# Attention and mixture-of-experts block: GpSimd shifts the 512-column score tiles, the gated bias is added as three bf16 rows, and waits at two joints are narrowed

## What was changed

- In `attend`, GpSimd does the `shift` of the four 512-column units of each step, in order with its copy of V. VectorE does the six others, and each of these keeps its place behind the next unit's `maximum`. VectorE's `maximum` waits for GpSimd where it reuses a buffer, and TensorE's `turn` waits for whichever engine did the unit.
- The gated bias is split into three bf16 parts in the preparation and stored as three rows of 256; in `feed` it is added by a bf16 matmul of 3 by 512.
- The engines of `attend` no longer wait for all stores of Q and K before they begin, and those of `feed` no longer for all stores of the contexts. The last reciprocal of the softmax sums, its store and the loads that need it come later in the order.

```diff
@@ prepare
-        nc.vector.tensor_tensor(gabo[:, :], gate[:, 0, :], bo[:, :], ALU.mult).then_inc(gate_done, 1)
+        after(dve, nc.vector.tensor_tensor(gabo[:, 0, :], gate[:, 0, :], bo[:, :], ALU.mult), own)
+        for i in range(PARTS - 1):
+            after(dve, nc.vector.tensor_copy(parts[:, i, :], gabo[:, i % 2, :]), own)
+            after(dve, nc.vector.tensor_tensor(gabo[:, 1 - i % 2, :], gabo[:, i % 2, :], parts[:, i, :],
+                                               ALU.subtract), own)
+        nc.vector.tensor_copy(parts[:, PARTS - 1, :], gabo[:, 0, :]).then_inc(gate_done, 1)
@@ attend
+    LONG = [u for u in range(NU) if units[u][0][1] == T - 1]
+    ALL = list(range(NU))
+    SHORT = [u for u in ALL if u not in LONG]
@@ attend, gpsimd
-                ahead.projected(pool)
+                def shift(n, u):
+                    hold(pool, maxed, n * NU + (u + 1))
+                    slot_free(pool, turned, n, u)
+                    pool.sem_inc(held, 1)
+                    r = u % SLOTS
+                    nc.gpsimd.tensor_scalar(shifted[:, r, :], scaled[:, r, :], 0.0, top[:, r, 0:1], ALU.max,
+                                            ALU.subtract).then_inc(pooled, 1)
+
                 def step(n, s):
-                    values(n + 1, 1 - s)
+                    for u in LONG[:2]:
+                        shift(n, u)
+                    values(n, s)
+                    for u in LONG[2:]:
+                        shift(n, u)
@@ attend, vector
                 def maximum(n, u, g):
+                    if (u - SLOTS) % NU in LONG and (u >= SLOTS or not isinstance(n, int) or n):
+
+                        hold(dve, pooled, upto(LONG, n if u >= SLOTS else n - 1, (u - SLOTS) % NU))
                     hold(dve, scores, n * NU + (u + 1))
...
-                        if u:
+                        if u and u - 1 in SHORT:
                             shift(n, u - 1)
-                        elif prev:
+                        elif not u and prev:
                             shift(n - 1, NU - 1)
...
-                ahead.projected(dve)
@@ attend, tensor
-                    pe.wait_ge(relued, n * NU + (u + 1))
+                    pe.wait_ge(pooled if u in LONG else relued, upto(LONG if u in LONG else SHORT, n, u))
...
-                pe.wait_ge(consts, 5)
                 for u in range(LEAD):
                     score(0, 0, u)
+                pe.wait_ge(consts, 5)
@@ feed
-        gabo = kit.sb("gabo", [1, 2, D])
-        one = kit.sb("one", [1, P])
+        gabo = kit.sb("gabo", [PARTS, 2, D], BF16)
+        one = kit.sb("one", [PARTS, P], BF16)
@@ feed, sync, gpsimd, vector, scalar
-                ahead.attended(sp)
-                ahead.attended(pool)
-                ahead.attended(dve)
-                ahead.attended(act)
...
-                ahead.invert(nc, dve, 2)
...
+                def inverses(b, s):
+                    if isinstance(b, int) and b == 0:
+                        ahead.invert(nc, dve, 2)
@@ feed, tensor
                         nc.tensor.matmul(ao[s][m][:, :, :], one[:, :],
-                                         room(b, s, ahead.gabo, gabo[:, s, :]).unsqueeze(1).to_broadcast([1, 2, D]), start=True, stop=False)
+                                         (ahead.gabo[b][:, :] if isinstance(b, int) and b < 2 else gabo[:, s, :]).unsqueeze(1).to_broadcast([PARTS, 2, D]), start=True, stop=False)
```

More of the change, by code:

```diff
@@ L87, in __init__ @@
         self.Wo = X_all[:, 38:40, :]
-        self.gabo = [X_all[0:1, 40 + b, :] for b in range(2)]
-        self.last_row = 41
+        self.last_row = 39
         self.parts = [(0, 2), (2, B - 3), (B - 3, B)]
@@ L102, in sums @@
     def sums(self, kit):
+        self.gabo = [kit.sb(f"gabo{b}", [PARTS, D], BF16) for b in range(2)]
         self.den = kit.sb("den", [P, B, N // 8])
@@ L146, in load_ga @@
         sp.dma_start(ga, dram["rows"][b, 0:1, :].partition_broadcast(P)).then_inc(sem, 16)
-        sp.dma_start(gabo, dram["rows"][b, 4:5, :]).then_inc(sem, 16)
+        sp.dma_start(gabo, dram["gabo"][b]).then_inc(sem, 16)
     def load_num(self, sp, dram, b, sem, to):
@@ L152, in load_num, with load_inv @@
             sp.dma_start(to[:, k, :], heads[b, k * 8:(k + 1) * 8, 0:HD, :]).then_inc(sem, 16)
-    def load_inv(self, sp, dram, b, sem, to, first_two=False):
+    def load_inv(self, sp, dram, b, sem, to, parts=(1, 2)):
         inv_rows = dram["inv"].rearrange("b (h n) -> b h n", n=N)
-        for part in (0,) if first_two else (1, 2):
+        for part in parts:
             sp.wait_ge(self.inv_out[part], 16)
@@ L170, in first_feed_loads @@
         for b in range(2):
-            self.load_ga(sp, dram, b, self.ga_in[b], self.ga[b], self.gabo[b])
+            self.load_ga(sp, dram, b, self.ga_in[b], self.ga[b], self.gabo[b][:, :])
             sp.wait_ge(self.ctx_out[b], 16 * ((HQ - 1) * B // 2 + 1))
@@ L178, in first_feed_loads @@
         for b in range(2):
-            self.load_inv(sp, dram, b, self.num_in[b], self.inv[b], first_two=True)
+            self.load_inv(sp, dram, b, self.num_in[b], self.inv[b], parts=(0,))
         self.store_inv(sp, dram, 1)
@@ L218, in prepare @@
     inv = kit.sb("inv", [P, N])
+    gneg = inv[0:B, :].rearrange("p (c n) -> p c n", c=2)
     rate = kit.sb("rate", [P, WIDE])
@@ L221, in prepare @@
     mod2 = kit.sb("mod2", [B, 2, D])
-    gabo = kit.sb("gabo", [B, D])
+    gabo = kit.sb("gabo", [B, PARTS - 1, D])
+    parts = kit.sb("parts", [B, PARTS, D], BF16)
     g = kit.sb("g", [B, 2, D])
-    gneg = kit.sb("gneg", [B, 2, D])
     gsgn = kit.sb("gsgn", [B, 2, D])
@@ L273, in sync_store @@
         sp.dma_start(dram["rows"][:, 2:4, :], mod2[:, :, :]).then_inc(rows_out, 16)
-        sp.dma_start(dram["rows"][:, 4, :], gabo[:, :]).then_inc(rows_out, 16)
+        sp.dma_start(dram["gabo"], parts[:, :, :]).then_inc(rows_out, 16)
     def sync_end(sp):
@@ L704, in attend @@
         relued = kit.sem("relued")
+        pooled = kit.sem("pooled")
         turned = kit.sem("turned")
@@ L722, in slot_free, with upto @@
                 eng.wait_ge(sem, (n - 1) * NU + (u + NU - SLOTS + 1))
+        def upto(which, n, u):
+            return n * len(which) + sum(v <= u for v in which)
         def block(s, h, j, first, count):
@@ L779, in _ @@
                                         fill=0.0, base=0, channel_multiplier=1).then_inc(consts, 1)
-                values(0, 0)
                 step(0, 0)
+                step(1, 1)
                 last = STEPS - B + 3
-                pairs(pool, 1, last, step)
+                pairs(pool, 2, last, step)
                 for n in range(last, STEPS):
-                    if n < STEPS - 1:
-                        step(n, n % 2)
+                    step(n, n % 2)
                     ahead.load_sums(pool, dram, n - last)
@@ L1129, in load_num @@
                 def load_num(b, s):
+                    if isinstance(b, int) and b == 4:
+                        ahead.attended(sp)
                     if later(b, 4):
@@ L1133, in load_num, with load_inv @@
                     ahead.load_num(sp, dram, b, ld1[s], num[:, s, :, :])
-                def load_inv(b, s):
-                    ahead.load_inv(sp, dram, b, ld1[s], inv[:, s, :, :])
+                def load_inv(b, s, parts=(1, 2)):
+                    if isinstance(b, int) and b == 4:
+                        ahead.store_inv(sp, dram, 2)
+                    ahead.load_inv(sp, dram, b, ld1[s], inv[:, s, :, :], parts)
                 def broadcast(dst, src, sem):
@@ L1171, in _ @@
                     load_ga(b, b % 2)
-                ahead.store_inv(sp, dram, 2)
                 for b in range(2, 4):
-                    load_inv(b, b % 2)
+                    load_inv(b, b % 2, (1,))
                 steps(sp, step)
@@ L1182, in _ @@
             def _(pool):
-                for b in range(B - 3, B):
-                    ahead.load_sums(pool, dram, b)
-                ahead.attended(pool)
                 nc.gpsimd.memset(half[:, :], -0.5).then_inc(S["set_up"], 1)
@@ L1211, in send @@
                             in_=rows[:, s, c, t, :], in_offset=None).then_inc(sent[s], 16)
+                for b in range(B - 3, B):
+                    ahead.load_sums(pool, dram, b)
                 root(0, 0)
@@ L1368, in step @@
                         residual(b + 1, 1 - s)
+                    inverses(b, s)
                     if within(b):
@@ L1855, in program @@
         "rate": scratch("rate_d", [H, P, WIDE]),
-        "rows": scratch("rows_d", [B, 5, D]),
+        "rows": scratch("rows_d", [B, 4, D]),
+        "gabo": scratch("gabo_d", [B, PARTS, D], BF16),
         "hT": scratch("hT_d", [B, P, KD, N]),
```

## What the kernel has to compute

```python
mod = (silu(c) @ wmod).reshape(16, 6, 1, -1)          # sa, ca, ga, sb, cb, gb
ga = (2 * (ga >= 0) - 1) * maximum(abs(ga), 0.25)      # gb likewise
h = layernorm(x) * (1 + ca) + sa
# attention: per head q, k, v from h
scores = relu(q @ k.T) * R_hat                         # R_hat: a table by distance
scores = where(causal, -inf, scores)
attn = softmax(scores / sqrt(16))
x = x + ga * ((attn @ v) @ Wo + bo)
h = layernorm(x) * (1 + cb) + sb
x = x + gb * (two routed experts(h) + shared expert(h))
```

## The kernel as it stood

| what | us |
|---|---|
| median of 3 runs | 1549.42 (1546.75 to 1551.77) |
| the profiled execution's own time | 1550.13 |
| its span | 1548.4 |
| TensorE busy / VectorE busy / ScalarE busy / GpSimd busy | 1418.4 / 1227.4 / 739.5 / 426.4 |
| 205 to 916 us (711 us, inside `attend`): TensorE / VectorE / ScalarE / GpSimd busy | 689.76 / 702.98 / 409.96 / 36.53, granted clock 1.00 |
| 960 to 1100 us (140 us, inside `feed`): TensorE / VectorE busy | 131.25 / 116.94, granted clock 0.71 |
| first VectorE work of `feed` starts | 951.54, after 8.81 idle that ended with the landing of the last contexts |

### Its profile

One profiled execution on the slowest core, in us unless ns is written; L12 is line 12 of the kernel. 1 busy time (PEld: TensorE's weight loads), 2 busy tenths in 40 slices (PEclk: granted clock), 3 DMA queues, 4 the chain that ended last, 5 costly groups with the idle time before them and its releaser, 6 DMA issues. The chain is left out here.

```text
span 1548.4 us, 36217 instructions
## 1 busy us (share of the span) xinstructions
PE 1418.4 (92%) x9827; PEld 921.3 (59%) x9847; DVE 1227.4 (79%) x4456; ACT 739.5 (48%) x1720; POOL 426.4 (28%) x463
## 2 busy tenths in 40 slices
PE   7999989999999999999999996999993699969997
PEld 4566656666666666666666663666663455636665
DVE  4877769999999999999999996888885455514444
ACT  2344435655556565555556552333323477723322
POOL 2445420000000000000001011567766000067773
PEclk9999999999999999999999998677665899989998
DMA  5866553333433343333333354975653344455553
GB/s 169 281 201 200 176 158 100 89 90 95 116 102 88 95 114 93 97 88 101 89 94 94 91 157 126 241 263 197 227 173 115 116 143 144 132 151 157 164 173 93
DMA packets 165631, 216.44 MB, mean 140 GB/s; under 512 B 20160, under 2 KB 121424, under 8 KB 165584
## 3 DMA queue, kind: packets, MB, share of 16 engines
q1 hardware_dynamic: 122480, 167.63, 36.8%
q10 hardware_dynamic: 31920, 28.06, 5.4%
q0 software_dynamic: 11184, 20.20, 4.8%
HBM read 133.43 MB, written 85.28 MB: 141 GB/s over the span
## 5 line engine op out<-in xcount | busy, mean ns | idle before, releaser
L928 ACT ACTIVATE att_prob<-att_t 128x512 f32<-128x512 f32 (+3 forms) x1024 | 401.4, 438 | 308.7 <-PE att_t L860 305.1
L796 DVE CUSTOM_DVE_ANT_0 att_scaled<-att_s,table 128x512 f32<-128x512 f32 (+3 forms) x1024 | 472.8, 493 | 8.0 <-PE att_s L844 8.0
L857 PE MATMUL att_t<-ident,att_shifted 128*128 128x128 f32 x2560 | 419.1, 277 | 15.9 <-DVE att_shifted L807 15.2
L807 DVE TENSOR_SCALAR att_shifted<-att_scaled,att_top 128x512 f32<-128x512 f32 (+3 forms) x1024 | 363.6, 390 | 0.0
L857 PEld LDWEIGHTS att_t<-ident,att_shifted 128*128 128x128 f32 x2560 | 297.3, 141 | 78.0 <-issue 34.9
L844 PE MATMUL att_s<-K,Q 96*128 96x512 bf16 (+3 forms) x1024 | 247.8, 304 | 5.6 <-POOL att_identb L778 5.6
L860 PE MATMUL att_t<-att_future,att_identb 128*128 128x128 bf16 x1024 | 224.1, 219 | 0.0
L766 POOL COPY att_V<-X_all 128x256 f32 (+1 forms) x64 | 25.7, 403 | 680.3 <-PE att_o L873 680.3
L873 PE MATMUL att_o<-att_prob,att_V 128*32 128x512 f32 (+3 forms) x2048 | 190.3, 444 | 1.3 <-ACT att_ctxT L906 1.3
L1761 POOL DMA_INDIRECT merge_routed<-done_d,slot x128 | 127.4, 995 | 195.0 <-POOLq L1548 156.3
L1209 POOL DMA_INDIRECT region_d<-feed_rows,feed_place x128 | 143.1, 1118 | 69.2 <-issue 49.4
(11 more groups left out here) (162 smaller groups left out, 1721.9 us busy)
## 6 DMA issues: line engine op xcount, KB each, us to landing
ctx_d<-att_ctxT ACTq DMA_DIRECT2D x64, 256.0 KB, 2.0
q_d<-proj_part SPq DMA_DIRECT2D x32, 384.0 KB, 2.5
k_d<-proj_part SPq DMA_DIRECT2D x32, 384.0 KB, 2.8
Q<-q_d SPq DMA_DIRECT2D x64, 192.0 KB, 2.9
K<-k_d SPq DMA_DIRECT2D x64, 192.0 KB, 3.4
exp_rows<-region_d ACTq DMA_DIRECT2D x39, 256.0 KB, 2.8
done_d<-exp_y SPq DMA_DIRECT2D x39, 256.0 KB, 2.2
proj_x<-in_x SPq DMA_DIRECT2D x16, 512.0 KB, 5.0
```

Source lines behind the costliest of these rows:

```text
L796: last = nc.vector.tensor_tensor_reduce(scaled[:, r, c:c + w], s_ps[r][:, c:c + w], table[:, g, h, N - w:N], 1.0, 0.0, ALU.mult, ALU.max, ...
L807: last = nc.vector.tensor_scalar(shifted[:, r, c:c + w], scaled[:, r, c:c + w], 0.0, top[:, r, i:i + 1], ALU.max, ALU.subtract)
L857: last = nc.tensor.matmul(t_ps[u % 2][:, c:c + P], shifted[:, u % SLOTS, c:c + P], ident[:, :], start=True, stop=c not in diagonal, is_tra ...
L928: nc.scalar.activation(out, src, ACT.Exp).then_inc(exped, 1)
```

## Expected

Attention was taken as bound by VectorE, with TensorE close behind. 1549 - 50 (attention) - 15 (feed) - 8 (joints) + 1 (bias splitting) = 1477; with some collisions 1480 us, range 1448 to 1535.

## On the chip

Change in run time: -2.7%.

The kernel after takes 1507.94 us (median of 4 runs, 1504.93 to 1509.21), the kernel before 1548.63 us in the same runs. The ratio is 0.9732, with a 95% interval of 0.971 to 0.9755: 40.7 us less. The time lies 28 us above the predicted 1480 us and inside the range of 1448 to 1535; 69 us had been forecast to go.

A forecast was written before the change was run, and what follows sets the result against it.

The forecast's parts named there:

- VectorE sets the step, and would need 9.7 us with four 0.40 us shifts gone: Attention: VectorE bounds the 11.3 us step; four 512-column shifts leaving it take off 1.6 us, which would bring 9.7.
- TensorE allows 10.2 to 10.5 us, likeliest 10.5: Attention: TensorE, estimated from dense stretches, needs 10.2 to 10.5 us a step; at about 10.5, 64 steps save about 50 us.
- the allowance for collisions: Attention, VectorE and GpSimd both touching SBUF: some share of collisions, raising the forecast from 1477 to 1480 us.
- GpSimd's shift takes 0.6 to 0.8 us and yields to VectorE: Attention: GpSimd arrives during VectorE's pair and itself waits; its shift takes 0.6 to 0.8 us, with over 1.5 us of room.
- The slower end I had named: Attention: GpSimd blocks VectorE's second shift 0.6 us, four times a step; step 12.1 us, kernel near 1578; slower had chance 0.11.
- Feed gives 15 us: Feed: bf16 bias matmuls fall from 3.5 to under 1 us a sequence; about 1 us a sequence saved, 15 in all.
- this bound: Feed: the next bound is near, VectorE busy 117 of 140 us and routing tying both engines into one loop.
- The joints give 8 us: Joints between the kernel's parts: about 8 us given back, most of it the 8.8 us in front of feed.

## Afterwards

### Why the prediction was right in direction and too low

The main cause of the measured 40.7 us: four of ten score shifts a step left VectorE, which had been busy in all of 400 us of attention and set the step, and the step of attention fell from 11.31 to 10.87 us. With the shifts put back on VectorE alone, and all else of the change kept, the kernel took 1535.67 us and the step 11.31 us again, so they bring 27.7 us (64 x 0.44 = 28). They bring no more because TensorE needs 10.87 us a step. The other parts bring 11.4 us (1547.09 to 1535.67, ratio 0.9883 to 0.9944).

*VectorE sets the step, and would need 9.7 us with four 0.40 us shifts gone.* Right for VectorE's own work: without the four 512-column shifts, the distances between the starts of its instructions add up to 9.7 us. With 384 of GpSimd's 512 columns and TensorE's mask matmuls left out together, the step fell to 10.11 us, and VectorE's 384-column shift took 415 ns, as before the change (423).

*TensorE allows 10.2 to 10.5 us, likeliest 10.5.* This is the term that was mis-sized, and it carries most of the miss. TensorE needs 10.87 us: with GpSimd's shift cut from 2.09 to 0.79 us the step stayed at 10.87, TensorE was busy in 400.00 of 400 us, and VectorE had 21 us of gaps, most of them for scores. By the starts of its matmuls the ten units take 8.02 us where I had put 7.7, the products with V 2.71 where I had put 2.5, and one transposition starts 0.14 us late because ScalarE still holds a turned tile. The trace before held the answer: TensorE lost 0.44 us to VectorE in a step of 11.31, so with VectorE out of the way it would need 10.87. I had estimated from dense stretches and not looked for that wait. The 0.37 us between 10.5 and 10.87 is 24 us over 64 steps, against a total miss of 28; the rest is feed, which gave 8 us less than forecast, less what the joints and the allowance for collisions gave back.

*GpSimd's shift takes 0.6 to 0.8 us and yields to VectorE.* Wrong in both halves, and only by luck did it cost almost nothing here. It takes 2.09 us, and VectorE does wait for it. I had counted on over 1.5 us of table products as room for it; between two pairs of shifts they take 1.30 to 1.36 us, and VectorE's next pair starts 1.4 to 1.8 us after GpSimd's shift does, which is too early for 2.09. Four such shifts on scratch data, that nothing waits for, put into the kernel before, made a step 1.1 us longer and the kernel 73 us slower. In the kernel after such waits put VectorE's limit at about 10.80 us instead of 9.70: that is the step without the mask matmuls, where VectorE had no gap at all and its 384-column shift took 682 ns. The slower end I had named was this mechanism at 0.6 us a collision, 2.4 us a step. Without the mask matmuls they cost 0.24 to 0.31 us each, four a step, and in the kernel after VectorE's 10.80 stayed just under TensorE's 10.87. So the kernel sits on two limits 0.07 us apart; taking away either (384 of GpSimd's 512 columns, or the mask matmuls) gives 0 to 0.07 us, taking away both 0.76.

*Feed gives 15 us.* It gave 7.0 (257.96 to 250.94). The matmul term was nearly right, 3.5 to 1.1 us a sequence where I had put under 1, but a sequence became only 0.33 us shorter, 13.91 to 13.58. Most of TensorE's time turned into waiting for VectorE: over nine sequences the bias matmuls took 20.9 us less (30.4 to 9.5), and TensorE waited 13.0 us for the modulated rows that it transposes, where it had waited 0.8. These waits are over 3 us each and fall on every other sequence. TensorE looked like the limit, busy 131 of 140 us; that its work and the loop through routing and modulation were nearly equally long is my reading, and no run tests it. I had named this bound and still counted three times what it left.

*The joints give 8 us.* Slightly more: 3.8 us ahead of attention and 6.4 ahead of feed in the traces. With feed's 7.0 that is 17.2 us, where the kernel with all shifts back on VectorE gained 11.4 (8.7 to 18.1): the two agree only within that interval, so the share of each is not known better than to a few us. The timeline of the kernel after at the second joint:

```profile
912.00 0.59 ACT L932 COPY att_ctxT<-att_o 128x512 f32<-128x512 f32 x1 [2.52 <-PE att_o L899]
912.01 0.96 ACTq L936 DMA_DIRECT2D ctx_d<-att_ctxT  x2
...
914.47 1.33 DVE L1274 TENSOR_TENSOR feed_CT<-X_all 128x1024 f32<-128x1024 f32 x1 [2.90 <-DMA X_all<-inv_d]
```

VectorE's first product starts 2.46 us after the start of the last copy of a context. It no longer waits for that context's store, whose landing had held it for 8.81 us, only for the inverse sums it multiplies by.

### What to carry to other kernels

An engine with gaps of 2% isn't a reserve of 2%, or of anything: ask what the engine would need if nothing kept it waiting, before work is taken off the engine that leads. The starts of its matmuls tell it: compare the same hand-over in each unit of a step, and add up what comes late behind the leading engine (0.44 us of 11.31 here). Relieving that engine gives back no more than this. When two limits lie close, taking away one at a time shows nothing in either run, and each seems to acquit its suspect; only the run with both away, and the busy time that moves from engine to engine between the runs, tells it. Before work goes to GpSimd, time that very operation there, and time the old kernel with it running unused: the second number is what it costs VectorE where VectorE sets the pace.

### What the runs showed of the hardware

GpSimd's `tensor_scalar` with two operations and a scalar per partition, f32 in SBUF, took 2.09 us for 512 columns and 0.79 for 128: 3.4 ns a column. VectorE's, by 291 and 491 ns for the same widths, takes 0.52 ns a column. The Trainium skill, "GPSIMD Engine Reference", Engine selection, says that elementwise work with one input is roughly at line rate on GpSimd; this case's operation was not, with 2.09 us beside 0.49.

VectorE's wait for GpSimd is sharp at one end. One shift of each in the kernel after, first GpSimd's and then VectorE's, from two narrow windows of the timeline:

```profile
607.15 2.09 POOL L788 TENSOR_SCALAR att_shifted<-att_scaled,att_top 128x512 f32<-128x512 f32 x1 [0.65 <-PE att_t L886]
```

```profile
608.60 0.72 DVE L834 TENSOR_SCALAR att_shifted<-att_scaled,att_top 128x128 f32<-128x128 f32 x1
```

GpSimd ends at 609.24 and VectorE, which needs 0.29 us for this shape, at 609.32. Over 300 to 850 us of that kernel all 202 VectorE pairs that began in the last 0.7 us of a GpSimd shift had a first shift that ended 77 to 84 ns behind it. The table products of VectorE, between them, kept their length (684 ns for 512 columns, 693 before). The Trainium skill, "SBUF — State Buffer", Who interferes with whom, says that a VectorE `tensor_scalar` in a two-port mode and a GpSimd operation share a port pair and that the later one blocks until the first is done; these records agree with it. They don't where GpSimd is in the middle of its operation. In the kernel before with the unused shifts, 89 VectorE shifts of 128 columns that started 0.8 to 0.9 us into a GpSimd shift took 276 ns, as long as undisturbed ones; here are one VectorE pair (timeline, VectorE alone) and the GpSimd shift around it (timeline, GpSimd alone):

```profile
605.97 0.60 DVE L825 TENSOR_SCALAR att_shifted<-att_scaled,att_top 128x128 f32<-128x128 f32 x2
```

```profile
605.14 2.15 POOL L778 TENSOR_SCALAR att_idle<-att_idle,att_level 128x512 f32<-128x512 f32 x1
```

The pair of 605.97 runs at full speed inside the GpSimd shift. In the same kernel those that started in its first 0.3 us were held: 44 that began 0.16 us in ended 0.94 us after its start, and 45 that began 0.29 us in ended 0.76 us after it. So in this case GpSimd held VectorE when VectorE began in the first 0.3 us, or 1.4 to 1.8 us in, of about 2.1 us, and not when it began 0.7 to 1.1 us in. The ends of GpSimd's operations in a profile are rough, and what it does in the three stretches was not looked into.
